# Z of a job in one three-bank unit, with its products and the averages in four column groups

**Profile.** The page is one execution under the profiler, slowest core; times in us unless marked ns, Lnnn a source line. Parts: engine busy times, 40 slices in busy tenths (PEclk is TensorE's granted clock), DMA queues, the critical chain, the costliest instruction groups (busy, mean ns, idle before and its releaser), DMA issues.

```text
span 114.8 us, 2145 instructions; the slowest of 8 cores (113.1 to 114.8 us)
## 1 busy us (share of the span) xinstructions
PE 102.4 (89%) x582; PEld 61.1 (53%) x582; DVE 100.1 (87%) x247; ACT 74.4 (65%) x195; POOL 67.6 (59%) x144
## 2 busy tenths in 40 slices
PE   4974899999899999999999999999999999988800
PEld 3744485653555556455546753853754555744400
DVE  6051894996999999999999999999999999999991
ACT  4024449999899889798799897576298666430000
POOL 5005104805949999279196699597929859199000
PEclk9999999999999999999999999999999999999975
DMA  2989999999999499653059969596965065978794
GB/s 58 256 246 296 319 300 335 361 326 325 353 301 274 102 207 378 140 124 161 0 111 198 273 252 205 212 289 116 285 132 204 2 128 117 364 149 273 305 358 164
DMA packets 6555, 25.83 MB, mean 225 GB/s; under 512 B 784, under 2 KB 784, under 8 KB 6544
## 3 DMA queue, kind: packets, MB, share of 16 engines
q1 hardware_dynamic: 5040, 19.79, 49.1%
q0 software_dynamic: 1504, 5.91, 26.9%
HBM read 10.36 MB, written 9.44 MB: 172 GB/s over the span
## 4 chain that ended last, share of the span: by engine, by line
DVE 27%; issue 19%; POOL 18%; PE 15%; DMA 12%; ACT 4%; SPq 2%; POOLq 0%; DVEq 0%
POOL s_wide L384 16%; DVE z_ps L579 15%; DMA x_sb<-x 12%; PE z_ps L458 10%; DVE x_sb L587 5%; PE rows_ps L442 4%; DVE y_sb L579 4%; POOL x_sb L390 2%; ACT act_junk L334 2%; SPq L296 1%; ACT s_rows L354 1%; DVE beta L560 1%; SPq L298 1%; DVE var L529 1%; DVE stat_ps L552 0%
## 5 line engine op out<-in xcount | busy, mean ns | idle before, releaser
L384 POOL PARTITION_BROADCAST s_wide<-s_rows x128 | 59.4, 586 | 29.3 <-ACT s_rows L354 26.2
L458 PE MATMUL z_ps<-x_sb,wt 128*128 128x288 f32 x256 | 74.4, 425 | 2.5 <-DVE x_sb L587 1.7
L458 PEld LDWEIGHTS z_ps<-x_sb,wt 128*128 128x128 f32 x256 | 44.9, 190 | 29.3 <-DVE x_sb L587 11.9
L579 DVE SCALAR_TENSOR_TENSOR z_ps<-z_ps,beta,s_wide 128x576 f32<-128x576 f32 x44 | 36.0, 819 | 0.6
L334 ACT ACTIVATE act_junk<-x_sb 128x1152 bf16<-128x1152 f32 x30 | 34.6, 1154 | 2.1 <-DMA x_sb<-x 1.3
L587 DVE TENSOR_TENSOR x_sb<-z_ps,x_sb 128x576 f32<-128x576 f32 x44 | 33.3, 756 | 0.6
L442 PE MATMUL rows_ps<-x_sb,summing 128*32 128x288 f32 x256 | 22.2, 418 | 1.9 <-DMA x_sb<-x 1.8
L326 ACT ACTIVATE s_rows<-rows_ps 128x288 f32<-128x288 f32 x32 | 12.9, 402 | 12.0 <-PE rows_ps L442 11.3
L354 ACT ACTIVATE s_rows<-s_rows,s_bias,inv_var 128x288 f32<-128x288 f32 x32 | 18.3, 618 | 2.9 <-DVE s_bias L535 2.7
L579 DVE SCALAR_TENSOR_TENSOR y_sb<-z_ps,beta,s_wide 128x576 f32<-128x576 f32 x20 | 16.1, 814 | 1.0 <-DVE beta L560 0.7
L390 POOL DMA_DIRECT2D x_sb<-y_sb x10 | 8.9, 891 | 8.1 <-DVE y_sb L579 8.1
(11 more groups left out here) (37 smaller groups left out, 34.3 us busy)
## 6 DMA issues: line engine op xcount, KB each, us to landing
x_sb<-x SPq DMA_DIRECT2D x16, 576.0 KB, 17.7
out<-x_sb SPq DMA_DIRECT2D x15, 576.0 KB, 3.3
x_sb<-y_sb POOLq DMA_DIRECT2D x10, 576.0 KB, 5.2
w_in<-w SPq DMA_DIRECT2D x2, 448.0 KB, 9.5
out<-x_sb SPq DMA_DIRECT2D x2, 288.0 KB, 2.2
b_in<-b POOLq DMA_DIRECT2D x2, 3.5 KB, 8.4
```

Source lines behind the costliest of these rows:

```text
L384: nc.gpsimd.partition_broadcast(s_wide[:, p % S_RING, ROW * j:ROW * (j + 1)], s_rows[row, p % ROW_RING], channels=C).then_inc(s_spread, 1)
L458: mm = nc.tensor.matmul(z_of(p, a)[:, k], wt[:, layer], unit_of(x_sb[:, g], a)[:, k], start=True, stop=True)
L579: nc.vector.scalar_tensor_tensor(out=to, in0=z, scalar=beta[:, column:column + 1], in1=unit_of(s_wide[:, p % S_RING], a), op0=ALU.add, op1 ...
```

**Old kernel.**

| | before |
|---|---|
| time, median of 3 | 118.04 us (117.54 to 118.58) |
| span of the profiled execution, slowest core | 114.8 us (cores 113.1 to 114.8) |
| TensorE matmul busy | 102.4 us, 89% |
| TensorE weight load busy | 61.1 us, 53% |
| VectorE busy | 100.1 us, 87% |
| ScalarE busy | 74.4 us, 65% |
| GpSimd busy | 67.6 us, 59% |
| mean granted clock by core | 0.982 to 0.996 |
| DMA | 25.83 MB, mean 225 GB/s |

**Computes.**

```python
def layer(x, w, b):            # w: (128*7, 128); b: (128*7,)
    v = (x - mean(x, group)) / sqrt(var(x, group) + 1e-5)   # 32 groups along the last axis
    kern = einsum('bchw,fc->bfhw', v, w) + b[None, :, None, None]
    kern = kern.reshape(B, 128, 7, H, W)
    return x + einsum('bchw,bokhw->bohw', v, kern)
x = layer(layer(x, w0, b0), w1, b1)      # x: (4, 128, 192, 192) float32
```

**Patch.** Z of a job becomes one unit of three banks with 384 columns each, in a ring of two. VectorE multiplies and adds 1152 columns at once; only the last job is taken in three parts, each stored by itself. Each product is split into four column groups of 32 output channels, and so are the averages. A job has 24 weight loads and 24 matmul passes for z instead of 8 of each. GpSimd spreads all four rows of a job in one go. The tables of places are rewritten in units of jobs (the position tables are cut below: each item keeps its job, and several items that stood between the two halves now stand before or after a whole multiply).

```diff
@@ constants
...
-ADD_PLACES = {0: 8.05, 1: 21.05, 2: 14.05, 3: 27.05, 4: 29.05, 5: 34.05, 7: 40.05, 8: 44.05, 9: 53.05, 11: 57.05}
+ADD_PLACES = {0: 4.025, 1: 10.525, 2: 7.025, 3: 13.525, 4: 14.525, 5: 17.025, 7: 20.025, 8: 22.025, 9: 26.525, 11: 28.525}
...
 STORE_ORDER = (0, 2, 1, 3, 4, 5, 6, 7, 8, 9, 10, 12, 13, 11, 14)
 
@@ -76,12 +74,12 @@
 ROW_RING = 12
 S_RING = 3
 Y_RING = 4
-Z_RING = 3
+Z_RING = 2
+Z_BANKS = 3
+BANK = 512
 
 ROW_AT = 48
 QUADRANT = 32
-Z_BANKS = 2
-UNITS = 2
 
 IDENT_STEPS = 3 + C // QUADRANT
 
@@ -124,10 +122,10 @@
         dve = dict(OTHER_DVE_PLACES)
         dve.update({("step", n, i): at for n, places in enumerate(STEP_PLACES) for i, at in enumerate(places)})
         self.act = self.by_place(act, len(self.jobs))
-        self.pe = self.by_place(pe, UNITS * len(self.jobs))
-        self.dve = self.by_place(dve, 2 * UNITS * len(self.jobs))
-        self.pool = self.by_place({("add", g): at for g, at in ADD_PLACES.items()}, UNITS * len(self.jobs))
+        self.pe = self.by_place(pe, len(self.jobs))
+        self.dve = self.by_place(dve, 2 * len(self.jobs))
         self.turn_at = self.sums_after_turn()
+        self.pool = self.by_place({("add", g): at for g, at in ADD_PLACES.items()}, len(self.jobs))
 
     @staticmethod
     def squared_by_dve(job):
@@ -161,14 +159,13 @@
 def build(nc, x, w0, b0, w1, b1, out):
     GROUPS, _, N = x.shape
     COUNT = C * N
-    UNIT = N // UNITS
-    Z_COLS = UNIT // Z_BANKS
+    Z_COLS = N // Z_BANKS
     ROWS = C // QUADRANT
     ROW = N // ROWS
     plan = Plan(GROUPS)
     jobs, slot, batches = plan.jobs, plan.slot, plan.batches
     turn_at = plan.turn_at
-    assert ROWS % UNITS == 0 and max(ROW, Z_COLS) <= 512 and ROW * ROWS == Z_COLS * Z_BANKS * UNITS == N
+    assert ROW * ROWS == Z_COLS * Z_BANKS == N and Z_COLS <= BANK
 
     ctx = ExitStack()
     with ctx:
@@ -206,9 +203,9 @@
         ident = sb("ident", [C, C])
         along = sb("along", [C, QUADRANT])
         across = sb("across", [C, QUADRANT])
-        z_ps = ctx.enter_context(nc.psum_tensor("z_ps", [C, Z_RING, Z_BANKS, 512], F32))
-        rows_ps = ctx.enter_context(nc.psum_tensor("rows_ps", [C, 512], F32))
-        stat_ps = ctx.enter_context(nc.psum_tensor("stat_ps", [C, 512], F32))
+        z_ps = ctx.enter_context(nc.psum_tensor("z_ps", [C, Z_RING, Z_BANKS, BANK], F32))
+        rows_ps = ctx.enter_context(nc.psum_tensor("rows_ps", [C, BANK], F32))
+        stat_ps = ctx.enter_context(nc.psum_tensor("stat_ps", [C, BANK], F32))
 
 
         turned = (z_ps[:, Z_RING - 1, 0, 0:C], rows_ps[:, ROW:ROW + C])
@@ -264,9 +261,15 @@
             layer, g = jobs[p]
             return layer == 1 and g in ADD_BY_DMA
 
+        def parts_of(p):
+            return 3 if p == len(jobs) - 1 else 1
+
         def added_count(p, a):
 
-            return sum(a + 1 if q == p else UNITS for q in range(p + 1) if not by_dma(q))
+            return sum(a + 1 if q == p else parts_of(q) for q in range(p + 1) if not by_dma(q))
+
+        def multiplied_count(p, a):
+            return sum(parts_of(q) for q in range(p)) + a + 1
 
         def wait_x(e, p):
 
@@ -274,16 +277,26 @@
             if layer == 0:
                 e.wait_ge(x_loaded[g], 16)
             else:
-                e.wait_ge(added, added_count(slot[0, g], UNITS - 1))
+                e.wait_ge(added, added_count(slot[0, g], 0))
 
         def wait_rows_kept(e, p):
             e.wait_ge(rows_kept, plan.count(plan.act, "rows", p))
 
-        def unit_of(tile, a):
-            return tile[:, UNIT * a:UNIT * (a + 1)].rearrange("p (k n) -> p k n", k=Z_BANKS)
+        def banks_of(p, a):
+            size = Z_BANKS // parts_of(p)
+            return range(size * a, size * (a + 1))
+
+        def columns_of(p, a):
+            banks = banks_of(p, a)
+            return slice(Z_COLS * banks.start, Z_COLS * banks.stop)
+
+        def part_of(tile, p, a):
+
+            return tile[:, columns_of(p, a)].rearrange("p (k n) -> p k n", n=Z_COLS)
 
         def z_of(p, a):
-            return z_ps[:, (UNITS * p + a) % Z_RING, :, 0:Z_COLS]
+            banks = banks_of(p, a)
+            return z_ps[:, p % Z_RING, banks.start:banks.stop, 0:Z_COLS]
 
         block = ctx.enter_context(nc.Block())
 
@@ -302,13 +315,13 @@
                 if g in ADD_BY_DMA:
                     sp.wait_ge(y_added[g], 16)
                 else:
-                    sp.wait_ge(added, added_count(slot[1, g], UNITS - 1))
+                    sp.wait_ge(added, added_count(slot[1, g], 0))
                 sp.dma_start(out[g], x_sb[:, g]).then_inc(stored, 16)
-            for a in range(UNITS):
-                part = slice(UNIT * a, UNIT * (a + 1))
+            for a in range(parts_of(slot[1, last])):
+                part = columns_of(slot[1, last], a)
                 sp.wait_ge(added, added_count(slot[1, last], a))
                 sp.dma_start(out[last][:, part], x_sb[:, last, part]).then_inc(stored, 16)
-            sp.wait_ge(stored, 16 * (GROUPS + UNITS - 1))
+            sp.wait_ge(stored, 16 * (GROUPS - 1 + parts_of(slot[1, last])))
 
         @block.scalar
         def _(act):
@@ -374,27 +387,27 @@
 
         @block.gpsimd
         def _(pool):
-            def spread(p, a):
-
-                if a == 0:
-                    pool.wait_ge(rows_scaled, p + 1)
-                    wait(pool, y_ready, UNITS * (p + 1 - S_RING))
-                for j in range(ROWS // UNITS * a, ROWS // UNITS * (a + 1)):
+            def spread(p):
+
+                pool.wait_ge(rows_scaled, p + 1)
+                if p >= S_RING:
+                    pool.wait_ge(y_ready, multiplied_count(p - S_RING, parts_of(p - S_RING) - 1))
+                for j in range(ROWS):
                     row = slice(QUADRANT * j, QUADRANT * (j + 1))
                     nc.gpsimd.partition_broadcast(s_wide[:, p % S_RING, ROW * j:ROW * (j + 1)],
                                                   s_rows[row, p % ROW_RING], channels=C).then_inc(s_spread, 1)
 
             def add_by_dma(g):
 
-                pool.wait_ge(y_ready, UNITS * (slot[1, g] + 1))
+                pool.wait_ge(y_ready, multiplied_count(slot[1, g], 0))
                 pool.dma_start(x_sb[:, g], y_sb[:, ADD_BY_DMA.index(g) % Y_RING],
                                accum_op=ALU.add).then_inc(y_added[g], 16)
 
             for l, b in enumerate((b0, b1)):
                 pool.dma_start(b_in[:, l], b.rearrange("(o k) -> o k", k=TAPS)).then_inc(b_loaded[l], 16)
-            for h in range(-1, UNITS * len(jobs)):
+            for h in range(-1, len(jobs)):
                 if h >= 0:
-                    spread(h // UNITS, h % UNITS)
+                    spread(h)
                 for item in plan.pool[h]:
                     add_by_dma(item[1])
 
@@ -428,8 +441,11 @@
                         pe.wait_ge(squared_by_dve, SQUARE0_ON_DVE.index(job[1]) + 1)
                     else:
                         pe.wait_ge(squared, plan.count(plan.act, "square", p))
-                nc.tensor.matmul(stat_ps[:, 0:2 * at.stop].rearrange("p (j g) -> p j g", j=2), averaging[:],
-                                 x_sums[:, :, of], start=True, stop=True).then_inc(stat_ready, 1)
+                for j in range(ROWS):
+                    part = slice(QUADRANT * j, QUADRANT * (j + 1))
+                    mm = nc.tensor.matmul(stat_ps[part, 0:2 * at.stop].rearrange("p (j g) -> p j g", j=2),
+                                          averaging[:, part], x_sums[:, :, of], start=True, stop=True)
+                mm.then_inc(stat_ready, 1)
 
             def channel_sums(p):
 
@@ -443,31 +459,34 @@
                                           x_sb[:, jobs[p][1], ROW * j:ROW * (j + 1)], start=True, stop=True)
                 mm.then_inc(rows_summed, 1)
 
-            def products(p, a):
+            def products(p):
                 layer, g = jobs[p]
-                before = UNITS * p + a - Z_RING
+                before = p - Z_RING
                 if before == -1:
                     pe.wait_ge(row_ready[0], 1)
-                elif before >= 0 and by_dma(before // UNITS):
-                    pe.wait_ge(y_ready, before + 1)
+                elif before >= 0 and by_dma(before):
+                    pe.wait_ge(y_ready, multiplied_count(before, 0))
                 elif before >= 0:
-                    pe.wait_ge(added, added_count(before // UNITS, before % UNITS))
+                    pe.wait_ge(added, added_count(before, 0))
                 wait_x(pe, p)
                 pe.wait_ge(wt_ready, layer + 1)
-                for k in range(Z_BANKS):
-                    mm = nc.tensor.matmul(z_of(p, a)[:, k], wt[:, layer], unit_of(x_sb[:, g], a)[:, k], start=True,
-                                          stop=True)
-                mm.then_inc(prod_ready, 1)
+                for a in range(parts_of(p)):
+                    for k in banks_of(p, a):
+                        for j in range(ROWS):
```

(41 more changed lines are left out.)

**Estimate beforehand.** VectorE was taken to set the pace from about 36 us to the last add, TensorE and the loads between 12 and 36 us. The sum was 118.0 - 6 - 2 + 4 = 114.0 us, range 110.8 to 117.5.

**After the run.** Slower: a run takes 4.4% more time than it did.

The changed kernel takes 123.44 us (123.04 to 126.43, four runs) against 118.21 us before (four runs). The ratio is 1.0436, 95% interval 1.0398 to 1.0474: slower by 4.4%, 5.2 us. The forecast was 114.0 us.

The account below looks back on a forecast made before the run.

Parts of the forecast that it names:

- VectorE's saving: On VectorE, whole-job instructions save about 0.3 us in 22 jobs, 0.1 to 0.2 in ten: 8 us, perhaps 6 effective.
- The price of whole-job release: Products start only after the whole job two before is released; VectorE waits 0.7 us, ten times: 3 to 4 us.
- TensorE's column groups: On TensorE before 36 us, a job takes 2.1 instead of 2.35 us, in some eight jobs: 2 us gained.
- The feared way to slower: On TensorE, four groups' weight loads are not hidden in 24 passes: products 2.7 us a job, 121 us; slower 0.10.

**Why the prediction was wrong.**

**The outcome and its main cause.** The kernel became 5.2 us slower (123.44 us), where 4 us faster was forecast. The main cause is that everything was moved from half-job to whole-job grain: row sums, averages and VectorE's small steps (the statistics between its multiplies and adds) now stand gathered in half as many gaps, and z passes between the engines only whole. With the three banks, the ring of two and the column groups kept, but hand-over and all places put back to two parts a job, the kernel took 120.10 us (1.0155 of before against 1.0436), so 2.8 of the 4.4 per cent go with the grain. Within it the places of VectorE's small steps weigh most: with them alone back at whole-job places the same kernel took 123.47 us (1.046). The whole-job hand-over on top cost about what the wide instructions saved. In a rough sum from the 118.2 us before: column groups -1.0, three banks with a ring of two +2.8 (its cause open), places of VectorE's steps +3.4, hand-over +7.2 and fewer instructions -6.7 give 123.9 us, where 123.44 was measured. The last two terms are of one core, the others of the slowest core.

**The step that failed: the places, left out.** The change rewrote the tables that say where side work stands, and the forecast's sum has no term for it. On one core, with two parts a job, putting TensorE's side work back alone changed nothing (span 120.4 to 120.5 us; the time went from 125.09 to 123.47 us, within the wide interval of the first), and putting VectorE's steps back as well gave 4.5 us (116.0 us), 3.4 us in the kernel's time. A small step between a multiply and its add costs nothing, and with the steps by halves 25 such gaps hide one, with whole-job places 11. The places of two engines belong together: in the kernel before, TensorE's side work gathered alone cost 8.3% (128.13 us), as VectorE's steps, left at their fine places, waited 8.8 us for averages. That is a mismatch the changed kernel does not have to this extent (2.2 us).

**VectorE's saving: right.** The forecast was about 8 us from fewer and wider instructions, 6 of them where VectorE sets the pace. At equal places, whole jobs against two parts saved 6.7 us of VectorE's busy time (102.2 to 95.5 us); multiply and add of 1152 columns took 1422 and 1352 ns against 819 and 756 for half. Against the kernel before only 4.7 us are seen (100.2 to 95.5); the difference fits the 1.9 us that steps in fewer gaps cost. The Trainium skill, "VectorE: DVE Perf Modes", section "The TRN2 errata — SBUF-src ops pay a fixed extra latency per instruction", gives (N + 151)/0.96 ns for a float32 tensor_tensor. As an estimate by that rule, an add of 576 columns takes 757 and one of 1152 takes 1357 ns; the trace agrees with 756 and 1352, though one operand here is in PSUM.

**The price of whole-job release: right mechanism, priced too low.** The forecast was that VectorE would wait about 0.7 us for each of ten jobs added by DMA, 3 to 4 us net. On core 4, four of the ten jobs after such ones did wait, 0.8 to 1.4 us and 4.7 us in all; the one of 1.40 us arose as row sums waiting for ScalarE stood ahead of the products. Handing over in two parts took 7.2 us of VectorE's idle time away (25.4 to 18.2 us on that core) and the waits for z went from 6.4 to 0.9 us. So this term was 7 us and not 4, and it consumed the whole saving: the two spans are 120.9 and 120.4 us. The forecast priced the products' own 2.1 us and not the row sums and averages queued in front of them. It also left out the rows of s: a whole multiply needs all four spread rows. The view of waits names 1.8 us for them in the first third, and one more of 1.9 us at 29.60 us on that core, listed as `issue`, ends about when GpSimd's fourth row is done (the spreads run from 27.61 us, 0.46 us each).

**TensorE's column groups: right in direction, half the size.** 2.1 us a job was forecast, and 24 passes take 2.12 us. The forecast gain was 2 us, and the kernel before with nothing but the groups added gained 1.0 us (117.35 us, ratio 0.9915). The mis-sized part is the time before: the forecast had 2.35 us for a job's eight full-width passes, from the pace of four, but where eight ran in a row the kernel before took 2.21 us, so a job saves 0.1 us and not 0.25:

```profile
62.49 2.21 PE L458 MATMUL z_ps<-x_sb,wt 128*128 128x288 f32 x8
```

The Trainium skill, "TensorE: Matmul & The Clock Gate", section "Part 3: Packing small matmuls — row/col tiling", says that matmuls in different tile positions run concurrently. The trace agrees: at the full-width pace of 0.277 us a pass of 288 columns, 24 passes of 384 columns one after another would take some 8.9 us, as an estimate, and they took 2.12 us.

**The feared way to slower was another one.** It was that weight loads of the four groups would be exposed, with 2.7 us a job and 121 us. The products took 2.12 us, so the kernel became slower without it.

**What stays open.** The kernel with hand-over and all places put back to two parts a job still stands 2.4 per cent above the one with the groups alone (1.0155 against 0.9915). Between them are the layout in banks of 384 columns, the ring of two jobs, and a first part that needs three spread rows instead of two. Its VectorE waits 1.0 us for spread rows and 0.9 us for z on core 4, where the kernel before waits for neither; these were not separated by a run. The remainder is uncertain itself, as the interval of the 1.0155 is 1.0045 to 1.0266. From 72 to 108 us this kernel ran at a granted clock of 0.81 with TensorE busy for 11.4 to 12.0 of each 12 us, so the clock may have a part; the kernel with the groups alone had a mean as low (0.92 on core 4) and was fast. How much of the 4.5 us for the steps would return in the kernel with whole-job instructions was not tried either; there the gaps between two halves do not exist.

**What to carry to other kernels.**

When units of work are made larger to save fixed costs, count what stood between the small ones: side work gathered in fewer gaps hides less, and where it waits for another engine, all that stands behind it in its engine's order waits too. Read from the trace how many gaps hide a small instruction for nothing, and price the hand-over by the whole queue of the producer, not by the producer's instruction alone. Change places on all engines together, as moving them on one engine alone cost 8.3% here and gained nothing in another case.

**What the hardware showed that was not expected.**

- A small VectorE instruction between a multiply and the add that reads it is free: with 768 columns 1.05 us from one to the other with it, 1.06 without. Two of them cost 0.12 us, as the mean of eight gaps (none to 0.15 us). After the add one is not quite free: 0.94 us to the next multiply against 0.87.
- The granted clock is not the time. With z in column groups the mean over the cores was 0.90 to 0.92 by execution, against 0.95 to 0.96 with full-width z beside it, and the kernel was 0.85% faster. The kernel before with TensorE's side work gathered had 0.985 to 0.992 by core and was the slowest (128.13 us). In the changed kernel it was 0.948 to 0.987 by core. The clock does show in the matmuls: with z in column groups a unit's products took 1.38 us where it was 0.81, and 1.15 to 1.18 us where it was 1.00.
- On one core of the profiled execution of the changed kernel (core 3) the granted clock was at its lower level, 1.2 GHz, from 12.5 to 18.7 us. TensorE had worked 0.29 us of the 2.5 us before and waited 2.27 us for a load of x. The products of the first job took 4.07 us there, against 2.12 to 2.14 us for a job's products at full clock, and the core ended at 124.7 us where the others ended between 120.2 and 121.8 us.

```profile
10.00:12.50 2.50, 0.29 (x3) 0.10 (x1) 0.06 (x1) 0.35 (x2) 1.91 (x4) 0.97 1.00 318
12.50:18.70 6.20, 6.14 (x42) 2.11 (x42) 2.65 (x10) 1.65 (x4) 0.00 (x0) 0.50 0.99 331
```
